# A transformer tower on one core: probabilities scaled on VectorE from two buffers, and the orders of the engines rearranged

## The diff under test

- `Pr` has two buffers, and the exponentials of unit u wait for the transposes of unit u-2. The scaling of `Pr` goes from GpSimd to VectorE, right behind the reciprocal.
- The global steps from the second on get lists of their own, in which the scores of unit u+1 stand ahead of the transposes of `Pr` of unit u, and the output projection starts earlier, into bank A2.
- The third product of the up projection goes to bank A0, not A2.
- One-element activations (`warm_table`) load ScalarE's tables for Gelu and Exp at set places of a local step.
- Half of the splits of the next layer's weights go to the last step of a layer. The splits of `W1` are cut into smaller operations.
- The copy `xsh` goes from VectorE to ScalarE. The copy `xf` of the residual is dropped: the layer norm reads the residual itself.
- The norms of the two halves have buffers of their own (`rn`), transposes of q need not wait for k, and some calls change places. The masked value is -1e25 and no longer -1e30.

```diff
-UP_BANK = (2, 1, 2, 2, 2, 2)
+UP_BANK = (2, 1, 0, 2, 2, 2)
...
-        Pr = sb("Pr", [P, 2, 2, 3, P])
+        Pr = sb("Pr", [P, 2, 2, 2, 3, P])
...
+            def global_step(b):                      # TensorE
+
+                turn_qk(b, 0)
+                scores(b, 0)
+                turn_qk(b, 1)
+                if b.f:
+                    ln_mean(b)
+                project(b, 0)
+                if b.f:
+                    ln_var(b)
+                project(b, 1)
+                if b.f:
+                    ln_turn(b)
+                scores(b, 1)
+                turn_ps(b, 0)
...
             def exps(b, u):
 
                 n = UNITS * b.n_a + u
-                act.wait_ge(pe_pt, part(b, u, 0))
+                act.wait_ge(pe_pt, least(part(b, u - 1, 0)))
...
+            def take_input(b):                       # ScalarE
...
+                for k in range(KD):
+                    last = f(xsh[:, k, None, :], xT[:, k, ds(s, 1), 1 - k:SEQ + 1 - k], ACT.Copy)
+                last.then_inc(a_xs, 1)
...
+            def warm_table(b, i, kind):
+
+                act.wait_ge(a_warm, 2 * b.n_f + i)
+                f(warm[:, :], minus_half[:, :], kind).then_inc(a_warm, 1)
...
                 if b.a:
                     evac_p(b, 0)
                     exps(b, 1)
+                if ffn:
+                    warm_table(b, 0, ACT.Gelu)
...
                 if ffn:
                     gelus(b, 0)
                     gelus(b, 1)
                     gelus(b, 2)
+                    warm_table(b, 1, ACT.Exp)
...
-            def copy_f(b):
...
-            def reciprocals(b, u):
+            def scale_p(b, u):                       # VectorE
+
                 n = UNITS * b.n_a + u
                 dve.wait_ge(a_x, n + 1)
...
                 v.reciprocal(rr[:, u % 2, :], rs[:, u % 2, 0:8]).then_inc(v_rec, 1)
+                dve.wait_ge(v_rec, n + 1)
+                r = rr[:, u % 2, :].rearrange("p (e a t) -> p e a t", e=2, a=2)
+                for a in range(2):
+                    x = Pr[:, u % 2, :, a, 0:2, :]
+                    v.tensor_tensor(x, x, r[:, :, a, :, None].to_broadcast((P, 2, TT, P)), ALU.mult).then_inc(v_p, 1)
+                if b.a.kind == "G":
+                    x = Pr[:, u % 2, :, :, 2, :]
+                    v.tensor_tensor(x, x, r[:, :, :, 1, None].to_broadcast((P, 2, 2, P)), ALU.mult).then_inc(v_p, 1)
...
                 if b.f:
                     centre(b)
+                if first and b.q.kind == "L":
+                    layer_tables(b)
+                if b.a:
+                    scale_p(b, 0)
                 if b.d:
                     add_ffn(b)
                 if ffn:
                     gate_biases(b)
-                if first and b.q.kind == "L":
-                    layer_tables(b)
-                if b.a:
-                    reciprocals(b, 0)
                 if b.f:
                     variance(b)
...
-            def scale_p(b, u):                       # GpSimd
-
-                pool.wait_ge(v_rec, UNITS * b.n_a + u + 1)
-                r = rr[:, u % 2, :].rearrange("p (e a t) -> p e a t", e=2, a=2)
-                for a in range(2):
-                    x = Pr[:, :, a, 0:2, :]
-                    p.tensor_tensor(x, x, r[:, :, a, :, None].to_broadcast((P, 2, TT, P)), ALU.mult).then_inc(g_p, 1)
```

More of the change, by code:

```diff
@@ L279, in l, with rest @@
                 body(Body(Stage("L", s, layer), a, f, d, SEQS + n, SEQS + n - 1, n_f, n_d, SEQS + n - 2))
+            def rest(layer, end):
+                l(layer, 0)
+                l(layer, 1)
+                l(layer, 2)
+                with eng.Fori(3, end) as s:
+                    l(layer, s)
             g(0, None, None)
@@ L304, in bodies, with residual, next_cuts @@
             body(Body(None, None, None, last(SEQS - 1), SEQS + n, SEQS + n, n, n - 1, SEQS + n))
+        def residual(x, k):
+            s = x.seq
+            if x.kind == "G":
+                return hT[:, k, ds(s, 1), :]
+            return xT[:, k, ds(s, 1), 1 - k:SEQ + 1 - k]
+        def next_cuts(b):
+            if b.q is None or not isinstance(b.q.seq, int):
+                return ()
+            layer = 0 if b.q.kind == "G" else b.q.layer + 1
+            if b.q.seq == 0:
+                return tuple((layer, i) for i in range(0 if b.q.kind == "G" else 3, 6))
+            if b.q.seq == SEQS - 1 and (b.q.kind == "G" or not isinstance(b.q.layer, int) or b.q.layer < DEPTH - 1):
+                return tuple((layer + 1, i) for i in range(3))
+            return ()
         def pairs(eng, step):
@@ L611, in body, with local_step @@
                     held["T0"] = held["T1"] = [(a_pt, part(b, 0, 0))]
+                if b.a is None or b.a.kind == "L":
+                    local_step(b)
+                else:
+                    global_step(b)
+            def global_step(b):
[12 more added lines that the diff above has]
+                turn_ps(b, 0)
+                if b.f:
+                    ln_spread(b)
+                project(b, 2)
+                project(b, 3)
+                values(b, 0)
+                turn_qk(b, 2)
+                scores(b, 2)
+                turn_ps(b, 1)
+                project(b, 4)
+                project(b, 5)
+                values(b, 1)
+                turn_qk(b, 3)
+                scores(b, 3)
+                turn_ps(b, 2)
+                project(b, 6)
+                project(b, 7)
+                values(b, 2)
+                project(b, 8)
+                project(b, 9)
+                out_project(b, (0, 1, 2, 3))
+                turn_ps(b, 3)
+                out_project(b, (4, 5))
+                values(b, 3)
+                project(b, 10)
+                project(b, 11)
+                out_project(b, (6, 7))
+            def local_step(b):
                 ffn = b.f is not None and b.f.kind == "L"
-                early = b.a is not None and b.a.kind == "L"
                 if b.a:
@@ L772, in cut_w1 @@
                 act.wait_ge(w_1, 16 * (b.q.layer + 1))
-                f(W1h[:, :, :], W1raw[:, :, :], ACT.Copy).then_inc(a_w1h, 1)
+                for k in range(KD):
+                    f(W1h[:, k, :], W1raw[:, k, :], ACT.Copy).then_inc(a_w1h, 1)
             def evac_q(b, u):
@@ L829, in body, with global_step @@
             def body(b):
+                if b.a is None or b.a.kind == "L":
+                    local_step(b)
+                else:
+                    global_step(b)
+            def global_step(b):
+                later = next_cuts(b)
+                start = isinstance(b.q.seq, int) and b.q.seq == 0
+                evac_q(b, 0)
+                take_input(b)
+                exps(b, 0)
+                evac_q(b, 1)
+                if b.f:
+                    squares(b)
+                if start:
+                    cut_qkv(*later[0])
+                evac_chunk(b, 0)
+                evac_chunk(b, 1)
+                evac_p(b, 0)
+                exps(b, 1)
+                evac_q(b, 2)
+                evac_chunk(b, 2)
+                evac_chunk(b, 3)
+                if start:
+                    cut_qkv(*later[1])
+                evac_p(b, 1)
+                for x in () if start else later[0:2]:
+                    cut_qkv(*x)
+                exps(b, 2)
+                evac_chunk(b, 4)
+                evac_chunk(b, 5)
+                if start:
+                    cut_qkv(*later[2])
+                evac_q(b, 3)
+                evac_p(b, 2)
+                exps(b, 3)
+                evac_chunk(b, 6)
+                evac_chunk(b, 7)
+                evac_chunk(b, 8)
+                evac_chunk(b, 9)
+                evac_p(b, 3)
+                for x in () if start else later[2:3]:
+                    cut_qkv(*x)
+                evac_chunk(b, 10)
+                evac_chunk(b, 11)
@@ L830, in body, with local_step @@
+            def local_step(b):
                 ffn = b.f is not None and b.f.kind == "L"
-                first = b.q is not None and isinstance(b.q.seq, int) and b.q.seq == 0
+                later = next_cuts(b)
+                start = b.q is not None and isinstance(b.q.seq, int) and b.q.seq == 0
                 second = b.q is not None and b.q.kind == "L" and isinstance(b.q.seq, int) and b.q.seq == 1
-                if first:
-                    cut_qkv(b, *CUTS[0])
+                if b.a is None and start:
+                    for x in later:
+                        cut_qkv(*x)
@@ L835, in body @@
                 if b.a:
                     evac_q(b, 0)
-                if first:
-                    cut_qkv(b, *CUTS[1])
+                if b.q:
+                    take_input(b)
+                if start and b.a:
+                    cut_qkv(*later[0])
                 if b.a:
                     exps(b, 0)
-                if first:
-                    cut_qkv(b, *CUTS[2])
-                if b.a:
                     evac_q(b, 1)
@@ L863, in body @@
                     evac_q(b, 2)
```

(69 more changed lines are left out.)

221 lines of the change are left out of this document (100 added, 121 removed).

## The computation

```python
# global layer
scores = jnp.einsum('bqhd,bkhd->bhqk', rot(q), rot(k)) / 8.0
pattern = softmax(where(causal, scores, -inf))
out = einsum('bqhd,hdm->bqm', einsum('bhqk,bkhd->bqhd', pattern, v), W_O) + b_O
...
# each of six local layers, on x with half its features shifted by one token
q, k = l2norm(q) * qs, l2norm(k) * ksc           # then rotary with a scale
sim = where(mask, -max, einsum('bhwie,bhwje->bhwij', bq, bk2) * 8.0)
x = x + einsum('bhwij,bhwje->bhwie', softmax(sim), bv2) @ Wo
xn = (x - mu) / sqrt(var + 1e-5) * g + bln       # feed-forward
a, gate = split(xn @ W1 + b1); x = x + (a * gelu(gate)) @ W2 + b2
```

## Where the time went without the edit

| | |
|---|---|
| time, median of 3 | 4053.75 us |
| profiled execution | 4043.73 us |
| its span | 4041.9 us |
| TensorE busy | 3523.8 us (87%) |
| VectorE busy | 2605.9 us (64%) |
| ScalarE busy | 2099.7 us (52%) |
| GpSimd busy | 1781.4 us (44%) |

### Profiler output for the unedited kernel

How to read it: one execution, slowest core, us unless ns; L and a number is a source line. 1 busy time by engine, 2 the same in 40 slices (tenths; PEclk the granted TensorE clock), 3 DMA queues, 4 the chain that set the end, 5 groups by cost and what they waited for, 6 DMA issues and landing times.

```text
span 4041.9 us, 81782 instructions
## 1 busy us (share of the span) xinstructions
PE 3523.8 (87%) x28256; PEld 2895.4 (72%) x28256; DVE 2605.9 (64%) x4847; ACT 2099.7 (52%) x6400; POOL 1781.4 (44%) x1454
## 2 busy tenths in 40 slices
PE   4777777789998999989999988999899998999997
PEld 3666666577777777767777777777677777777776
DVE  7434444667667767676666677666776666666673
ACT  3444444555555555555555555555555555555553
POOL 6323324444445444454444455444544444544441
PEclk9888888899999999999999999999999999999999
DMA  3000001000000000010000100000010001000001
GB/s 96 4 4 3 3 5 37 28 1 1 0 21 25 22 1 0 0 35 25 8 0 0 35 12 22 1 0 16 20 32 1 0 0 35 25 8 1 0 0 42
DMA packets 45039, 57.76 MB, mean 14 GB/s; under 512 B 15632, under 2 KB 32012, under 8 KB 44696
## 3 DMA queue, kind: packets, MB, share of 16 engines
q1 hardware_dynamic: 43288, 50.78, 4.0%
q0 software_dynamic: 1536, 4.20, 0.4%
HBM read 50.77 MB, written 4.19 MB: 14 GB/s over the span
## 4 chain that ended last, share of the span: by engine, by line
issue 51%; POOL 28%; PE 13%; DVE 5%; ACT 3%; POOLq 1%; DMA 0%; DVEq 0%; ACTq 0%; SPq 0%
POOL Pr L1288 11%; POOL qr L1303 8%; POOL qr L1314 6%; PE S L542 2%; POOL Wl L1322 2%; ACT Pr L796 1%; POOL ry L1295 1%; PE A L426 1%; PE T L501 1%; PE S L476 1%; DVE xsh L952 1%; PE A L427 1%; PE A L428 1%; PE A L600 1%; DVE nm L1016 1%
## 5 line engine op out<-in xcount | busy, mean ns | idle before, releaser
L796 ACT ACTIVATE Pr<-S,nm 128x128 f32<-128x128 f32 x1792 | 634.6, 379 | 738.6 <-DVE nm L1016 593.1
L1288 POOL TENSOR_TENSOR Pr<-Pr,rr 128x512 f32<-128x512 f32 x448 | 550.6, 1249 | 1039.0 <-DVE rr L1034 1039.0
L1303 POOL TENSOR_TENSOR qr<-qr,t 128x512 f32<-128x512 f32 x448 | 584.4, 1306 | 881.8 <-DVE t L1052 876.9
L426 PE MATMUL A<-Wh,xsh 128*128 128x512 f32 x1344 | 596.3, 444 | 6.4 <-DVE xsl L974 3.7
L427 PE MATMUL A<-Wl,xsh 128*128 128x512 f32 x1344 | 540.5, 402 | 0.0
L428 PE MATMUL A<-Wh,xsl 128*128 128x512 f32 x1344 | 539.1, 401 | 0.0
L1314 POOL TENSOR_TENSOR qr<-qr,rn 128x512 f32<-128x512 f32 x384 | 388.6, 1044 | 223.7 <-DVE rn L945 223.7
L1016 DVE TENSOR_REDUCE nm<-S 128x8 f32<-128x1024 f32 x224 | 273.8, 1222 | 328.9 <-PE S L476 328.9
L501 PE MATMUL T<-idf,Pr 128*128 128x128 f32 x1920 | 297.8, 295 | 195.2 <-POOL Pr L1288 183.7
L1048 DVE TENSOR_TENSOR qr<-raw,tab 128x512 f32<-128x512 f32 x448 | 432.6, 966 | 44.1 <-ACT raw L762 42.8
L1052 DVE TENSOR_TENSOR t<-raw,tab 128x512 f32<-128x512 f32 x448 | 432.8, 966 | 0.0
(11 more groups left out here) (144 smaller groups left out, 7664.1 us busy)
## 6 DMA issues: line engine op xcount, KB each, us to landing
Wraw<-in_l_wqkv SPq DMA_DIRECT2D x72, 256.0 KB, 2.9
W1raw<-in_l_w SPq DMA_DIRECT2D x6, 1364.0 KB, 5.8
Wo<-in_l_wo SPq DMA_DIRECT2D x6, 1024.0 KB, 5.4
W<-in_l_w SPq DMA_DIRECT2D x6, 640.0 KB
kept<-hT SPq DMA_DIRECT2D x8, 256.0 KB, 2.5
qr<-kept SPq DMA_DIRECT2D x1, 2048.0 KB, 7.6
tab<-in_tab_l SPq DMA_DIRECT2D x6, 256.0 KB, 3.0
Wraw<-in_wq SPq DMA_DIRECT2D x4, 256.0 KB, 6.3
```

Source lines behind the costliest of these rows:

```text
L426: mm(ps[:, :], xsh[:, k, toks], Wh[:, k, kind, cols], start=(k == 0 and b.q.kind == "L"), stop=False)
L796: last = f(Pr[:, e, a, t, :], S[:, e, a * SEQ + t * P:a * SEQ + (t + 1) * P], ACT.Exp, bias=nm[:, u % 2, i:i + 1], accum_out=rs[:, u % 2, ...
L1288: p.tensor_tensor(x, x, r[:, :, a, :, None].to_broadcast((P, 2, TT, P)), ALU.mult).then_inc(g_p, 1)
L1303: p.tensor_tensor(chunk(slot), chunk(slot), t2[:, slot % 2, :], ALU.add).then_inc(g_add, 1)
```

## Timing with the edit

New time over old: 0.9175, so faster.

The kernel after takes 3718.36 us (median; 3714.9 to 3718.93), the one before 4052.44 us beside it: a ratio of 0.9175, 95% interval 0.9146 to 0.9205, so 8.2% or 334 us faster. The prediction's side was right and its size was half of the measured one.

The account below looks back on a forecast made before the run. The prediction took TensorE, with short waits behind the other engines, to bound the kernel. Its terms, 165 us local plus 45 us global less 40 us for VectorE, gave 170 us off, so about 3880 us, range 3770 to 4010.

Parts of the forecast that it names:

- The prediction's side: Whole kernel: the change makes it faster, chance 0.80; within 1% 0.10, slower 0.10.
- What bounds it: TensorE carries the time in local and global steps; the engines behind it stop it for short stretches.
- The terms for waits: TensorE's waits: 25 us of 500 back in local steps, 165 us in all, and 45 us in global steps.
- Its own work stays as it is: TensorE's busy time stays fixed; at most about 43 us of 500 local and 103 of 480 global can return.
- The charge of 40 us for VectorE: VectorE's list: operations queue behind scalings that wait for exponentials, costing 40 us; busy time 342.90 to about 378 us.
- Why the scaling helped: Probability scaling: VectorE takes 946 ns against GpSimd's 1285, right behind the reciprocal, shortening a wait of 14.6 us in 500.
- The bank: Up projection: a third bank removes TensorE's wait for a Gelu, 13.2 us in 500 and 86.0 over the run.
- The score chain in the global steps: Global steps: scores run ahead of the transposes; 45 of 103 us of TensorE's idle time expected back.

## Looking back

### Why the prediction was right in direction and wrong in size

**Main cause.** The kernel became faster because TensorE no longer waits for calls that stood late in VectorE's and GpSimd's in-order lists. Its waits for scaled probabilities (183.7 us) and for the layer norm's root (52.9 us) fell to 0.2 and 1.2 us; 154.8 us of them lay in the local steps, where nothing was left of them, and are most of the idle time that went there. Of the 325.5 us between the two profiled spans, 228 are idle time of TensorE that went (168 in local steps, 61 in global ones), and 97 are time that the same matmuls took less, at a granted clock of 0.96 for 0.87 in the global steps and 0.99 for 0.98 in the local ones. The scaling moved, those calls moved and an earlier output projection in the global steps took 178 us off by themselves; the rest came only with the other parts.

**What bounds it: right.** TensorE with short waits behind the other engines was the right reading, and the kernel after has it busy 92% of the span, up from 87%.

**The terms for waits: near in sum, in the local steps by luck.** The prediction had 165 us back in the local steps, from the waits for probabilities and for a Gelu, and 45 in the global ones. Idle time of TensorE fell by 168 and 61 us. But in the local steps the wait for probabilities gave 102.9 us, the wait for the root, for which the prediction had no term, 51.9, and in place of the Gelu wait (84.5 us) came another of 80.0. The sum came near because a term that was missing stood in for one that failed.

**"Its own work stays as it is": the step that failed most.** The prediction took TensorE's idle time (about 43 us of 500 in local steps, 103 of 480 in global ones) as all that could come back, with busy time fixed. But busy time depends on the waits: in a global step of the kernel before, a wait of 2.72 us was followed by 10.2 us at the half clock. Putting the output projection of the global steps into such a wait, in bank A2, and changing nothing else, took 24 us of idle and 28 us of busy time out of eight steps. In all, busy time gave 97 us that had no term, and the granted clock of 0.87 in the global steps, which the trace of the kernel before shows, was not used. Busy time times granted clock, an estimate from these figures, is 451 us before and 448 after in the global steps, so the clock accounts for nearly all that busy time fell there. The 97 us, the 40 us of the next paragraph and some 18 us of idle time beyond the terms are what lies between the 170 us forecast and the 325.5 of the profiled spans.

**The charge of 40 us for VectorE: nearly absent.** The prediction charged 40 us for operations that queue behind a scaling, and had VectorE's busy time in the local steps up by a tenth (343 to 378 us in 500). For the same 47 local steps it went from 2203.4 to 2238.0 us, 1.6% more. VectorE does wait for exponentials, 15.2 us in 500 at the reciprocals, but TensorE hardly waits for what queues behind them: with the scaling back on GpSimd and all else as in the kernel after, the local steps took 2960.1 us for 2966.0. And the scalings paid in part for themselves: the second product of VectorE's rotations went from 966 to 702 ns on average, and was back at 886 with the scaling back on GpSimd. The Trainium skill, "GPSIMD Engine Reference", section "Specifications", says that GpSimd shares its SBUF interfaces with VectorE, with contention where an instruction of VectorE has two SBUF inputs; these times, of a product with two such inputs, agree with it.

**Why the scaling helped: half right.** The prediction credited the faster engine (1285 against 946 ns) and the place right behind the reciprocal. The place of the reciprocal in the list counts as much. The scaling moved alone gained 141 us; the reciprocals of two units, their scalings and the root moved ahead of rotations and additions, with GpSimd still scaling, gained 111, and the waits for probabilities fell from 183.7 to 31.7 us. They are in large part substitutes: with every other part in place, taking the scaling back to GpSimd cost 12 us, with intervals that overlap.

**The bank: wrong mechanism.** The prediction had the Gelu wait of 86.0 us removed by the other bank. The wait went, and one of 80.0 us for a projection chunk took its place: in the trace the Gelu table load, 1.28 us, now stands ahead of that chunk's evacuation (that moving it back would end the wait was not tried). With the old bank back the kernel took 3758.45 us and the Gelu wait was 16.1 us, not 86.0, so most of it had gone without the bank. The bank is worth 40 us, 16.1 of them in Gelu wait and 26 in busy time, at a clock of 0.98 for 0.99.

**The score chain in the global steps: right sign, smaller share.** The prediction had the 45 us of the global steps from scores that run ahead of the transposes. The lists in which they do gave 21 of the 113 us there. The early output projection alone gave 52; with it, scaling on VectorE and the moved calls together gave 92.

**Still open.** The scaling on VectorE, the moved calls and the early output projection together make 178 us of the 334 in all, and 88 of 212 us in the local steps. The bank (40 us) and the moved weight splits (15 us) were priced by undoing them in the kernel after. The Exp load, the copies that left VectorE, the smaller `W1` splits, the second buffer for the norms, the transposes of q that no longer wait for k and the moved projection were not run alone, so how the rest of the local gain divides among them is not settled.

### What to carry to other kernels

When engines run in-order lists, look at what stands ahead of the call that the busiest engine waits for, before asking for a faster engine: reciprocals, scalings and a root moved ahead of calls that were not needed yet gained 111 us, the scaling moved to another engine 141, and both, with the output projection made early as well, 178. Price a wait of TensorE with the clock of the stretch behind it, not by its idle time alone. And taking away one wait can lengthen the next: with those calls moved, TensorE's waits at the up projection grew from 92 to 135 us, and the clock fell right behind 22 of 41 like waits for a Gelu, where it had fallen behind 3 of 41.

### What the runs showed of the hardware

- Waits of one length do not cost the same. In the local steps of the kernel after, 45 waits of 1.73 to 1.85 us stood ahead of the second up projection: among the matmuls of 256 columns right behind, up to twelve, some took 0.41 or 0.42 us in 15 cases, and in the other 30 they stayed at 0.28. Of 41 waits of 1.70 to 1.84 us ahead of the third up projection in the kernel before, 3 were followed so; with some calls moved, 22 of 41 waits of about 1.9 us.
- VectorE's products depend on what GpSimd does at the time. In one step of the kernel before, the second product of a rotation took 0.69 us while GpSimd was idle and 1.52 us while it scaled. Over the whole run this product takes 966 ns before, 735 ns with the scaling alone taken from GpSimd, 886 ns with the scaling put back on GpSimd in the kernel after, and 702 ns in the kernel after. GpSimd's load does not set it alone: with three parts of the change in place it takes 833 ns, though GpSimd is busy as long as with the scaling alone taken away (1197.0 and 1200.6 us).
- A table load put at a chosen place is not free because ScalarE has idle time: with 1.28 us of load ahead of one evacuation, TensorE waited for that evacuation 46 times, 80.0 us in all; by the rows of one step the load held it up by 1.40 us of a wait of 1.73.
